# Transposes of split values by DMA instead of TensorE, tanh in place, and a new loop order

**Trace summary.** One profiled execution on the slowest core, in us unless ns is written; L12 is line 12 of the kernel. 1 busy time (PEld: TensorE's weight loads), 2 busy tenths in 40 slices (PEclk: granted clock), 3 DMA queues, 4 the chain that ended last, 5 costly groups with the idle time before them and its releaser, 6 DMA issues.

```text
span 1620.9 us, 45468 instructions
## 1 busy us (share of the span) xinstructions
PE 1523.8 (94%) x16068; PEld 1318.5 (81%) x16068; DVE 1374.7 (85%) x2719; ACT 1195.2 (74%) x2684; POOL 703.5 (43%) x1134
## 2 busy tenths in 40 slices
PE   3889999999999999999999999999999999999843
PEld 2768788888988888888888888898888889888632
DVE  5768989898998989899898989889898989989564
ACT  4666677878777787878777787877778787877433
POOL 3224372734436272543636263453627354353320
PEclk9999999999999999999999999999999999999876
DMA  6221010101101010110102020110101011000000
GB/s 153 73 72 60 21 54 21 60 21 34 35 15 58 21 60 21 41 40 15 47 21 60 21 60 21 34 31 17 60 21 60 21 34 46 15 28 9 14 14 7
DMA packets 59696, 61.40 MB, mean 38 GB/s; under 512 B 5648, under 2 KB 56976, under 8 KB 59536
## 3 DMA queue, kind: packets, MB, share of 16 engines
q1 hardware_dynamic: 59536, 58.92, 12.5%
HBM read 50.51 MB, written 4.19 MB: 34 GB/s over the span
## 4 chain that ended last, share of the span: by engine, by line
PE 89%; DVE 5%; ACT 4%; POOL 2%; issue 1%; SPq 0%; DMA 0%; DVEq 0%; POOLq 0%; ACTq 0%
PE bank L911 53%; PE bank L981 7%; PE bank L956 7%; PE bank L1007 5%; PE bank L1079 3%; PE bank L1051 3%; PE bank L1097 2%; PE bank L1059 2%; PE bank L1086 2%; PE bank L1069 1%; PE bank L1040 1%; PE bank L1024 1%; PE bank L1092 1%; ACT E L617 1%; PE bank L934 0%
## 5 line engine op out<-in xcount | busy, mean ns | idle before, releaser
L503 POOL TENSOR_TENSOR E<-E,rden 128x512 f32<-128x512 f32 x256 | 265.8, 1041 | 560.5 <-DVE rden L717 560.3
L911 PE MATMUL bank<-pT_hi,c_hi 128*128 128x256 f16 x1024 | 279.7, 273 | 9.9 <-ACT E L617 8.2
L911 PE MATMUL bank<-c_hi,qp_hi 128*128 128x256 f16 x1024 | 281.2, 275 | 3.4 <-DVE qp_lo L696 3.2
L911 PE MATMUL bank<-c_lo,qp_hi 128*128 128x256 f16 x1024 | 281.2, 275 | 0.0
L911 PE MATMUL bank<-c_hi,qp_lo 128*128 128x256 f16 x1024 | 281.1, 275 | 0.0
L911 PE MATMUL bank<-pT_hi,c_lo 128*128 128x256 f16 x1024 | 279.4, 273 | 0.0
L911 PE MATMUL bank<-pT_lo,c_hi 128*128 128x256 f16 x1024 | 279.3, 273 | 0.0
L593 ACT ACTIVATE o_hi<-bank 128x512 f16<-128x512 f32 x256 | 153.4, 600 | 143.2 <-PE bank L911 141.1
L617 ACT ACTIVATE E<-bank,nmax 128x256 f32<-128x256 f32 x512 | 238.7, 481 | 15.7 <-DVE nmax L712 15.4
L590 ACT ACTIVATE pT_hi<-bank 128x512 f16<-128x512 f32 x256 | 152.9, 597 | 105.4 <-PE bank L981 105.3
L696 DVE TENSOR_TENSOR o_lo<-bank,o_hi 128x512 f16<-128x512 f32 x256 | 174.7, 687 | 36.5 <-ACT o_hi L593 33.5
(11 more groups left out here) (183 smaller groups left out, 4127.5 us busy)
## 6 DMA issues: line engine op xcount, KB each, us to landing
cst<-in_ctx_n SPq DMA_DIRECT2D x64, 256.0 KB, 2.8
cst<-in_ctx_t SPq DMA_DIRECT2D x64, 256.0 KB, 3.6
xin<-in_x SPq DMA_DIRECT2D x16, 256.0 KB, 3.4
x<-in_x SPq DMA_DIRECT2D x16, 256.0 KB, 3.2
kd<-k SPq DMA_DIRECT2D x128, 32.0 KB, 2.0
out_dram<-yo SPq DMA_DIRECT2D x16, 256.0 KB, 3.0
sT<-in_wq SPq DMA_DIRECT2D x4, 256.0 KB, 8.3
o_hi<-in_wkT SPq DMA_DIRECT2D x4, 256.0 KB, 5.9
```

Of the source, the lines that this page charges most:

```text
L503: pool.tensor_tensor(E[:, slot], E[:, slot], rden[:, slot, :].unsqueeze(2).broadcast_to([P, 2, NK]), ALU.mult).then_inc(scaled, 1)
L911: last = pe.matmul(o, a, b, start=(k == 0), stop=(k == n - 1))
```

**Timings so far.**

- time, median of 3: 1618.16 us
- profiled execution: its own time: 1622.69 us
- profiled execution: its span: 1620.9 us
- TensorE busy: 1523.8 us (94%)
- VectorE busy: 1374.7 us (85%)
- ScalarE busy: 1195.2 us (74%)
- GpSimd busy: 703.5 us (43%)
- chain that ended last, TensorE's share: 89%
- DMA moved: 61.40 MB, mean 38 GB/s

**Task.**

```python
def xattn(x1, x2, Wq, Wkv, Wo, bo):            # x2: 64 x 256 x 256
    q = x1 @ Wq                                # 16 heads of 64
    k, v = jnp.split(x2 @ Wkv, 2, axis=-1)
    attn = softmax(einsum('bhid,bhjd->bhij', q, k) * 64 ** -0.5)
    return merge_heads(einsum('bhij,bhjd->bhid', attn, v)) @ Wo + bo

def attn(x, Wq, Wk, Wv, gamma, beta):          # 16 heads of 16
    s = einsum('bqhd,bkhd->bhqk', x @ Wq.T, x @ Wk.T) * 256 ** -0.5
    out = einsum('bhqk,bkhd->bqhd', softmax(s * dist_w), x @ Wv.T)
    return layernorm(out) * gamma + beta

def ffn(x, w1, conv_w, conv_b, w2):
    h = einsum('bsd,hd->bsh', act_quant(x), weight_quant(w1))    # 256 -> 1024
    h = silu(depthwise_conv1d(h, conv_w, conv_b))                # 3 taps along s
    return einsum('bsh,dh->bsd', act_quant(h), weight_quant(w2))

x = x + xattn(layernorm(x), ctx_1024, ...)
x = x + attn(layernorm(x), ...)
x = x + ffn(layernorm(x), ...)
```

**Change tried.** The transposes of the probabilities (`T`), of the second attention's weights (`AT`), of the three layer norms' rows (`lnT`, `A2`, `F2`) and of the rounded hidden values (`F5`) leave TensorE. Values are split before the transpose, from SBUF, ScalarE making the high half (`PH`, `nH`, `AH`) and GpSimd the low one (`PL`, `nL`, `AL`); then a transposing DMA, issued by SyncE, turns both halves in one transfer (`DT`, `nD`, `AD`, `F5`). VectorE no longer makes those low halves. The transpose of the float32 `sT` (`F4`) stays on TensorE. The scaling on GpSimd is two instructions where it was one. `E`, the probabilities and `pT` have four, two and four buffers where `E` and `pT` had two. Tanh is written into `sT` instead of `th`. `ORDER` is laid out anew, and the rounding of the feed-forward weights moves later within iteration 1.

```diff
@@ buffers
-        E = sb("E", [P, 2, 2, NK], F32)
-        pT_hi, pT_lo = sb("pT_hi", [P, 2, 2, QH * S], F16), sb("pT_lo", [P, 2, 2, QH * S], F16)
+        E = sb("E", [P, NE, 2, 2, P], F32)
+        prob = sb("prob", [P, NP, 2, 2, 2, P], F16)
+        pT = sb("pT", [P, NT, 2, 2, QH * S], F16)
...
@@ SyncE
+                    elif k == "DT":
+                        sp.wait_ge(p_low, 16 * i + (e[1] + 1))
+                        sp.sem_inc(sp_passed, 1)
+                        if it.key != 0 or e[1] >= NT:
+                            sp.wait_ge(full, it.pv_full(e[1] - NT))
+                            sp.sem_inc(sp_passed, 1)
+                        sp.dma_start_transpose(pT[:, e[1] % NT].rearrange("p h t (j q) -> p (h t j) q", j=2),
+                                               prob[:, e[1] % NP].rearrange("p h t j k -> p (h t j k)")).then_inc(pT_in[e[1] % NT], 16)
...
+                        sp.dma_start_transpose(nT[:, e[1]], nb[:].rearrange("p (k t) -> p k t", k=NM)).then_inc(nT_in[e[1]], 16)
...
+                        sp.dma_start_transpose(turned[c][:].rearrange("p h t k q -> p (h t k) q"),
+                                               halves[:].rearrange("p h t d -> p (h t d)")).then_inc(rows_in[c], 16)
...
+                        sp.dma_start_transpose(p2[:].rearrange("p h j q -> p (h j) q"),
+                                               pa[:].rearrange("p h k -> p (h k)")).then_inc(p2_in[t], 16)
...
@@ GpSimd
                 pool.wait_ge(rden_done, idx + 1)
-                pool.tensor_tensor(E[:, slot], E[:, slot], rden[:, slot, :].unsqueeze(2).broadcast_to([P, 2, NK]),
-                                   ALU.mult).then_inc(scaled, 1)
+                pool.sem_inc(pool_passed, 1)
+                for j in range(2):
+                    last = pool.tensor_scalar(E[:, slot, :, j, :], E[:, slot, :, j, :], rden[:, slot, j:j + 1], 1.0, ALU.mult, ALU.mult)
+                last.then_inc(scaled, 1)
...
+                    elif k == "PL":
+                        pool.wait_ge(p_high, 16 * i + (e[1] + 1))
+                        flat = lambda t: t.rearrange("p t j k -> p (t j k)")
+                        pool.tensor_tensor(flat(prob[:, e[1] % NP, 1]), flat(E[:, e[1] % NE]), flat(prob[:, e[1] % NP, 0]),
+                                           ALU.subtract).then_inc(p_low, 1)
...
@@ ScalarE
-                    elif k == "T":
-                        act.activation(pT_hi[:, e[1] % 2], two(bank[:]), ACT.Copy).then_inc(hi_ready, 1)
+                    elif k == "PH":
+                        act.wait_ge(scaled, 16 * i + (e[1] + 1))
+                        if it.key > 0 or e[1] >= NP:
+                            act.wait_ge(*pT_landed(i, e[1] - NP))
+                        flat = lambda t: t.rearrange("p t j k -> p (t j k)")
+                        act.activation(flat(prob[:, e[1] % NP, 0]), flat(E[:, e[1] % NE]), ACT.Copy).then_inc(p_high, 1)
...
-                        act.activation(th[:], cv[:, kk % 2], ACT.Tanh, scale=0.5).then_inc(tanh_done, 1)
+                        act.activation(sT[:, 2 * kk:2 * kk + 2, :], cv[:, kk % 2], ACT.Tanh, scale=0.5).then_inc(tanh_done, 1)
...
@@ VectorE
-                    elif k == "T":
-                        low(pT_lo[:, e[1] % 2], two(bank[:]), pT_hi[:, e[1] % 2]).then_inc(moved_d, 1)
...
@@ TensorE
-                    elif k == "T":
-                        s = e[1]
-                        pe.wait_ge(scaled, 16 * i + (s + 1))
-                        for kt in range(2):
-                            for j in range(2):
-                                last = pe.transpose(bank[:, kt * 256 + j * P:kt * 256 + (j + 1) * P], E[:, s % 2, j, kt * P:(kt + 1) * P], ident[:])
                     elif k == "PV":
...
-                            whole(("T", s))
...
+                        pe.wait_ge(*pT_landed(i, e[1]))
```

The new order in its first third, beside the old one:

```diff
@@ ORDER
-    ("S", 3), ("LX", 0), ("X1",), ("F1a",), ("F1b",), ("T", 1),
-    ("S", 4), ("EX", 3), ("RC", 3), ("y", 0), ("T", 2), ("qp", 2, 0), ("qp", 2, 1), ("EX", 4), ("F2",), ("qp", 2, 2),
-        ("y", 1), ("A1",), ("RC", 4), ("PV", 2), ("T", 3), ("qp", 2, 3), ("F3", 0), ("F3", 1), ("A1a",),
...
+    ("S", 3), ("EX", 3), ("PH", 1), ("PL", 1), ("DT", 1), ("S", 4), ("F1a",), ("PH", 2), ("EX", 4), ("S", 5),
+    ("F1b",), ("PL", 2), ("EX", 5), ("LX", 0), ("RB",), ("nH", "F"), ("nL", "F"), ("RC", 3), ("y", 0), ("y", 1),
+    ("A1",), ("nD", "F"), ("qp", 2, 0), ("PV", 0), ("DT", 2), ("qp", 2, 1), ("PH", 3), ("PL", 3), ("RC", 4),
```

More of the change, by code:

```diff
@@ L123, in present @@
     k = e[0]
[L124 to L129, removed]
+    if k in STEP:
+        return 0 <= i + e[1] // STEPS < NG
     if k in ("qp", "q"):
         return cross and (e[1] < 4 or nxt)
+    if k in ("nH", "nL", "nD"):
+        return {"X": nxt, "A": prev, "F": ffn}[e[1]]
     if k in ("lnT", "X0", "X1", "X1a", "LX"):
@@ L148, in events @@
             out.append(e)
-            if e[0] == "T":
+            if e[0] == "DT":
                 out += WEIGHTS.get((i, e[1]), [])
+        elif i == 1:
+            out += QUANTIZE.get(e, [])
     return out
@@ L188, in n_moved_a, with _after, after_in @@
 def n_moved_a(e):
-    return {"EX": 1, "F4b": 2, "F5": 1}.get(e[0], 0)
+    return {"EX": 1, "F4b": 2}.get(e[0], 0)
+def _after(l, e):
+    return sum(n_full(x) for x in l[l.index(e) + 1:])
+AFTER_F6 = {2: _after(LISTS[2], ("F6",)), NG - 1: _after(LISTS[2], ("F6",)),
+            NG: _after(LISTS[NG - 1], ("F6",)), NG + 1: _after(LISTS[NG], ("F6",))}
+def after_in(key, e):
+    l = LISTS[{2: 2, NG - 1: 2, NG: NG - 1, NG + 1: NG}[key]]
+    return sum(n_full(x) for x in l[l.index(e) + 1:])
+AFTER_F3 = {k: after_in(k, ("F3", 3)) for k in (2, NG - 1, NG, NG + 1)}
 class Iteration:
@@ L224, in thru, with pv_full @@
         return self.before(f, sum(f(x) for x in self.events[:n + 1]))
+    def pv_full(self, k):
+        if ("PV", k) in self.events:
+            return self.thru(n_full, ("PV", k))
+        return self.thru_last(n_full, ("PV", k + STEPS))
     def bank(self, e):
@@ L262, in bank_free @@
             found.setdefault(f, []).append(sum(f(y) for y in l[l.index(release_event(x)) + 1:]))
[L263 to L266, removed]
+    return [(f, it.before(f, -min(after))) for f, after in found.items()]
 def program(nc, x, ctx_n, ctx_t, wq, wkT, wv, wo, bo, w2q, w2k, w2v, gamma, beta, w1T, w2T, cw, cb, dist, out):
@@ L358, in program @@
         x_in, xn_done, xres_in, xres_b = sem("x_in"), sem("xn_done"), sem("xres_in"), sem("xres_biased")
-        max_done, exp_done, rden_done, scaled = sem("max_done"), sem("exp_done"), sem("rden_done"), sem("scaled")
+        max_done, rden_done, scaled = sem("max_done"), sem("rden_done"), sem("scaled")
+        p_high, p_low, pT_in = sem("p_high"), sem("p_low"), [sem(f"pT_in{n}") for n in range(NT)]
+        sp_passed, pool_passed = sem("sp_passed"), sem("pool_passed")
         st_ready = {c: sem(f"stats_ready{c}") for c in "XAOF"}
@@ L362, in program @@
         steps_of = {c: sem(f"steps{c}") for c in "XAOF"}
+        rows_hi, rows_lo, rows_in = ({c: sem(f"{n}{c}") for c in "XAF"} for n in ("rows_hi", "rows_lo", "rows_turned"))
         padded, an_done, x1_beta = sem("padded"), sem("an_done"), sem("x1_beta")
@@ L374, in program, with pT_landed, nth, rows_read @@
         two = lambda t: t.rearrange("p (k t) -> p k t", k=2)
+        def pT_landed(i, k):
+            return pT_in[k % NT], 16 * (STEPS // NT) * i + 16 * (k // NT + 1)
+        def nth(it, c):
+            return {"X": it.i + 1 if it.key >= 0 else 0, "A": it.i - 1, "F": it.i - 2}[c]
+        def rows_read(it, c):
+            before = {"F": (), "A": (("F", -1), ("X", 1)), "X": (("A", 0), ("X", 1)), "O": (("X", 2), ("A", 0))}[c]
+            return next((rows_lo[p], it.i + n) for p, n in before
+                        if p == "X" and c != "O" or ("nL", p) in it.events)
+        def halves_read(it, c):
+            p = {"F": "X", "A": "F", "X": "A"}[c]
+            if c == "F" and it.key >= NG:
+                p = "A"
+            elif ("nD", p) not in it.events and c != "F":
+                p = "X"
+            return rows_in[p], 16 * {"F": it.i + (1 if p == "X" else -1), "A": it.i - 1 if p == "F" else it.i + 1,
+                                     "X": it.i if p == "A" else it.i + 1}[c]
         def iterations(eng, body):
@@ L411, in _, with next_blocks @@
                 sp.dma_start(dst[:], src).then_inc(small_in, 16)
-            for n in (2, 3):
-                sp.wait_ge(clo, n - 1)
-                load_ctx(n, n % 2)
+            def next_blocks():
+                for n in (2, 3):
+                    sp.wait_ge(clo, n - 1)
+                    load_ctx(n, n % 2)
             def next_ctx(i, b):
@@ L445, in body @@
                             sp.dma_start(kd[r, h], k2[r]).then_inc(kd_in, 16)
+                    elif k == "F5":
+                        sp.wait_ge(n_done, 2 * i + (e[1] - 3))
+                        sp.sem_inc(sp_passed, 1)
+                        if e[1] == 0:
```

(134 more changed lines are left out.)

102 lines of the change are left out of this document (54 added, 48 removed), and 55 rows, old and new, of tables (LAST, ORDER, WEIGHTS).

**Estimate beforehand.** TensorE was taken to set the loop's time: 1618 less 242 us gives 1376, plus 42 for stalls and 17 for the last groups makes 1435 us, range 1375 to 1580.

**Effect.** The kernel now needs 2.5% more time.

The kernel after took 1658.81 us, the median of four runs (1654.51 to 1661.52), against 1617.93 us before: ratio 1.0247, 95% interval 1.0226 to 1.0268. It is 41 us slower. The profiled execution took 1661.52 us, its span is 1659.7 us.

A forecast was written before the change was run, and what follows sets the result against it.

The forecast's parts named there:

- TensorE set the time: In the loop, PE is busy all 98.00 us of a 98 us stretch, so work leaving it counts fully until another engine fills.
- 242 us leave TensorE: Transposes of E, W, rows, nb and first layer norm leave TensorE: 242 us together, 15 us of each group's 98.
- four in-order engines this full stall for 3 us a group: In the loop, with TensorE at 83 us a group, stalls were allowed 3 us a group, 40 to 45 in all.
- GpSimd was forecast at 69 us a group: In each group, taking over the low halves lifts GpSimd from 45 to about 69 us.
- The 98 us that the forecast took for a group: Loop stretch read as one group: TensorE 98 us, to become 83 us after the change.
- not by 15: In each group, VectorE's work was to fall by about 15 us.
- 15 to 20 us go at the end: In the last groups, six hand-overs become split, split, DMA with landings of about 3 us, unhidden: some 15 to 20 us.
- the transfers hide: In the loop, about 105 MB of transposing transfers at 54 ns a 1 KB packet add 22 us a group, hidden.
- The feared 256-byte packets: Transposing DMAs might cut data into 256-byte packets at 54 ns each: 86 us a group, 98 with the old 12.
- the strongest way to a slower kernel: DMA filled by 256-byte packets, queueing and longer PV waits: kernel near 1720 us; chance of any slower result 0.23.

**Why the prediction was wrong.**

The main cause is waiting on TensorE that the new loop brought, and the half clock behind it: in the loop they took back all of the gain, so that the 41 us by which the kernel is slower stand before the loop's first store (21.3 us) and after its last one (18.8). With the keys of the first half of the second attention's scores taken from a tile that is always ready, the kernel took 1575.7 us instead of 1658.8; with one GpSimd subtraction moved as well, which had held up a short VectorE instruction and so a PSUM bank that TensorE waited for, it took 1553.0 us. These two waits, for the keys and for the bank, cost 106 us, more than the whole loss: 7.3 us in each of twelve periods, 14.4 us before the first store and 7.8 us after the last, in the profiled executions. In a period of the loop: TensorE's work fell from 93.0 to 81.9 us (its busy time at full clock in that last run). Half clock added 84.8 - 81.9 = 2.9 us, and idle time 8.1 us: 92.9 us in all. The 11.1 us that the transposes freed came back as 11.0.

- That TensorE set the time, so that what leaves it counts in full: held. With the four transposes of the probabilities replaced by one cheap matmul in the old kernel, 61 us came back (one execution).
- That 242 us leave TensorE: mis-sized. By the loop it is 11.1 us a group, by estimate 16 x 11.1 = 178 us. The term added busy time, and the busy time of four pipelined transposes, 0.60 us, includes an end that overlaps the next matmul, which starts 0.43 us after the first of them.
- That four in-order engines this full stall for 3 us a group: this is the step that failed. The stalls cost 8.1 us, and brought 2.9 us of half clock that the sum didn't have. The 3 us came from busy shares, which were about right: GpSimd was forecast at 69 us a group and had 69, and ScalarE kept 71 of its 74 us a period. (The 98 us that the forecast took for a group were the length of the stretch it had read; a group's period was 93.0.) VectorE fell by 7 us a period, from 83 to 76, and not by 15: instructions that the change leaves to it took longer, in the whole kernel `amx` 35.2 us instead of 5.7, the product `sT` 71.9 instead of 43.8 and `nb` 41.0 instead of 24.0, and their longest ones ran beside GpSimd instructions. But an average share doesn't tell where a chain has room. The eight key transfers need 8.6 us from the key matmul to the scores; the old order had 11.0 us of matmuls in between, the new one 5.0. That could be read from the diff and the old timeline: twelve entries of TensorE's stand between `Ak` (keys) and `AS` (scores) in the old list, five in the new one. Later in the period a 0.16 us VectorE instruction is held for 2.1 us by a GpSimd subtraction that the change added, and a PSUM bank comes free 2.5 us late.
- That 15 to 20 us go at the end, where hand-overs that were matmuls become split, split, DMA: the stretch from the loop's last store to the end grew by 18.8 us, which fits only by luck: 7.8 us of it were the two waits and went with them, and 11.0 are left. The start was not in the sum at all: the first store came 21.3 us later. The first matmul waits for the first transposed rows until 24.25 us, where the old kernel started its transposes at 13.20 us and the same matmul at 15.8, 8.5 us earlier; and 14.4 of the 21.3 us came back when the two waits were taken away.
- That the transfers hide: held in the loop. TensorE waited for transposed probabilities in two places, 6.8 us in the whole kernel, both outside the loop; and in the last groups, as the prediction said, nothing hid the others: 29.3 us for the feed-forward's transposed rows, 14.3 us for the hidden values and 5.6 us for the second attention's rows. The feared 256-byte packets are there (249 bytes in the mean), but a packet costs less than half of the 54 ns (below).
- That the strongest way to a slower kernel is DMA filling up with small packets: wrong. It ended slower with DMA at 45.7%, by waits and the clock.

Two attempts to cure the first wait by the order alone, the scores 4.6 us of TensorE's work later, took 1621.3 and 1618.8 us: the wait for the keys went, and one of 3.8 to 4.9 us for the feed-forward's hidden values `sT` came, on VectorE's in-order list. So in these runs the distances in the lists decided, and they are linked. What an order without these waits would take stays open; the run with both waits removed, 1553 us, leaves out part of the scores. The tanh in place was not tried by itself.

**What to carry to other kernels.**

When work leaves a full in-order engine, everything around it moves closer together: for each hand-over list what the chain needs (here 8.6 us) and how much work of the full engine the new order leaves to cover it (5.0 us), before the busy shares are added up. Price what leaves a pipelined engine from start to start, and reckon with the half clock that can follow a wait of TensorE: here 3.6 us of waiting cost 5.3. And work given to an idle GpSimd wasn't free here, where VectorE had a short instruction on the path at the same time.

**What the runs showed of the hardware.**

GpSimd held VectorE. `amx` (128x1 from two SBUF columns) took 0.16 us alone and 2.11 us beside a GpSimd subtraction, ending with it; `sT` took 0.68 us at its shortest and up to 2.54 us. One SBUF operand is enough for some: `nb` took 0.68 us at its shortest and 1.95 us beside GpSimd's 1.90 us instruction on W. The reduction `nm` took 1220 ns in both kernels, but it shows little, for GpSimd waits for it or makes its scaling meanwhile. The Trainium skill, page "GPSIMD Engine Reference", section "1. Specifications", says that the two engines share their SBUF interfaces and contend when a VectorE instruction has two SBUF inputs or runs in a 2-port performance mode. For two inputs this trace agrees, with 2.11 us for 0.16; no run here shows which mode `nb` ran in.

Transposing DMAs cost less a packet than the old mix of about 1 KB packets, though more a byte: the change added 421,376 packets and 104.9 MB, 249 bytes each, and (0.457 x 1659.7 - 0.125 x 1620.9) x 16 = 8,900 us of engine time, 21 ns a packet, where the old mix took 54. That is 249 / 21 x 16 = 190 GB/s while the engines are busy. The Trainium skill, page "DMA: Bandwidth & Descriptors", section "Latency and other measured facts", gives 261 GB/s for transposes with a non-contiguous middle dimension and about 350 to 400 GB/s for contiguous ones; here the measurement is lower than either and decides. SyncE was occupied 1.23 us by the issue of each of the 256 KB transposes, against 0.40 us for a plain 256 KB store.
